# A state-space block with a feed-forward layer: the B and C biases move into ScalarE's copy, and the order of all engines is laid anew

### What is the reference?

```python
x_path, z = split(layernorm(x) @ W_in.T); x_path = silu(x_path)
ssm = x_path @ W_x.T                             # 16 of B, 16 of C, dt_in, lam_in
Bn = rmsnorm(ssm[..., :16]   + B_bias, B_norm_w)
Cn = rmsnorm(ssm[..., 16:32] + C_bias, C_norm_w)
dt = softplus(dt_in * W_dt + b_dt); lam = sigmoid(lam_in)
Br, Cr = rope(Bn, angles), rope(Cn, angles)      # angles = cumsum(mean(dt)) * softplus(freqs)
dA = exp(A * dt)
u  = (1 - lam) * dt * dA * Bx_prev + lam * dt * Bx    # Bx = Br * x_path
h  = dA * h + u                                  # scan over time
y  = (sum(h * C, -1) + x_path * D) * silu(z)
x  = x + layernorm(y @ W_out.T)
x  = x + layernorm(ffn(layernorm(x)))
```

### What was edited?

Three things. The biases of B and C are loaded as one column of 34 values (two zeros for dt and lambda), and ScalarE's copy out of the PSUM bank becomes an activation with that column as bias; on GpSimd the addition falls away, the square is taken from `ssm` itself, the multiplication by the factor reads `ssm`, and `s_bc`, which lets DVE overwrite `ssm`, is raised behind that multiplication. In tile 2 DVE takes the product of pair 2 in place of pair 3. And the steps and banks of nearly all tasks are other ones.

```diff
-DVE_PAIRS = ((4,), (1, 6), (3, 5, 6), (1, 6))
+DVE_PAIRS = ((4,), (1, 6), (2, 5, 6), (1, 6))
 FILLS = (
-    ("lw0", -3, 1), ("lq0", -3, 2), ("lw1", -2, 1), ("lq1", 0, 2), ("lw2", 5, 1), ("lq2", 4, 2), ("lw3", 14, 0),
-    ("lq3", 16, 0), ("wt0", -3, 0), ("wt1", 9, 0), ("wt2", 14, 2), ("wt3", 22, 1), ("gt0", 14, 1), ("gt1", 19, 0),
-    ("gt2", 27, 0), ("gt3", 38, 3), ("z0", 4, 0), ("z1", 6, 1), ("z2", 8, 0), ("z3", 7, 3), ("out0", 44, 2),
-    ("out1", 41, 3), ("xt0", -21, 2), ("xt1", -21, 1), ("px0", -20, 0), ("px1", -19, 1), ("px2", -19, 2),
+    ("lw0", -3, 1), ("lq0", -2, 2), ("lw1", -4, 0), ("lq1", 2, 2), ("lw2", 6, 1), ("lq2", 7, 2), ("lw3", 15, 1),
+    ("lq3", 17, 0), ("wt0", -1, 0), ("wt1", 9, 1), ("wt2", 14, 0), ("wt3", 21, 1), ("gt0", 14, 1), ("gt1", 20, 3),
+    ("gt2", 29, 3), ("gt3", 36, 2), ("z0", 4, 0), ("z1", 8, 1), ("z2", 8, 0), ("z3", 6, 3), ("out0", 42, 2),
+    ("out1", 41, 0), ("xt0", -21, 3), ("xt1", -20, 2), ("px0", -20, 0), ("px1", -19, 1), ("px2", -20, 3),
...
 ACT_AT = {
-    "ssm_rows": -17, "fac_x": -23, "fac_bc": -14, "fac_attn": 45, "fac_ffn": 46, "fac_hid0": 57, "fac_hid1": 67,
-    "fac_last0": 58, "fac_last1": 68, "norm_x": -23, "move_x": -21, "silu_x": -19, "lam": -13, "turned": -13,
-    "qdiag": -5, "soft": -16, "sines": -10, "rows": -8, "diag0": -4, "diag1": 0, "diag2": 5, "diag3": 2, "w0": -1,
-    "w1": 9, "w2": 16, "w3": 24, "g0": 15, "g1": 19, "g2": 28, "g3": 39, "silu_z": 8, "ffn_norm": 46, "move_h": 48,
+    "ssm_rows": -17, "fac_x": -22, "fac_bc": -14, "fac_attn": 43, "fac_ffn": 44, "fac_hid0": 58, "fac_hid1": 67,
+    "fac_last0": 59, "fac_last1": 68, "norm_x": -22, "move_x": -21, "silu_x": -18, "lam": -12, "turned": -13,
+    "qdiag": -6, "soft": -15, "sines": -9, "rows": -7, "diag0": -4, "diag1": -4, "diag2": -1, "diag3": 1, "w0": 0,
+    "w1": 9, "w2": 15, "w3": 22, "g0": 15, "g1": 20, "g2": 29, "g3": 38, "silu_z": 8, "ffn_norm": 45, "move_h": 48,
...
 DVE_AT = {
-    "x_stats": -23, "ssm": -16, "squares": -15, "cb": -8, "sums": -12, "cum": -11, "lambda": -7, "w0": -3, "q0": -2,
-    "w1": -2, "q1": 2, "w2": 6, "q2": 8, "w3": 15, "q3": 16, "blast": 17, "attn_sum": 45, "hid0": 57, "hid_out0": 58,
-    "hid1": 67, "hid_out1": 68, "last_sum0": 59, "last_sum1": 69,
+    "x_stats": -23, "ssm": -15, "squares": -14, "cb": -7, "sums": -12, "cum": -11, "lambda": -6, "w0": -2, "q0": -1,
+    "w1": -2, "q1": 3, "w2": 7, "q2": 8, "w3": 16, "q3": 18, "blast": 22, "attn_sum": 44, "hid0": 57, "hid_out0": 58,
+    "hid1": 67, "hid_out1": 68, "last_sum0": 60, "last_sum1": 69,
 }
 POOL_AT = {
-    "bc": -16, "scale_bc": -14, "angles": -10, "rope": -10,
+    "bc": -16, "scale_bc": -13, "angles": -10, "rope": -9,
 }
 SP_AT = {
-    "x": -33, "rows": -14, "pieces": -10, "blast": 17, "res": 47, "out": 78,
+    "x": -11, "rows": -11, "pieces": -7, "blast": 27, "res": 50, "out": 70,
 }
...
-        bc_bias_sb = sb("bc_bias_sb", [P, NS, 2])
+        row_bias = sb("row_bias", [NSSM, 1])
...
-                       (bc_bias_sb[:, :, :], bc_bias.partition_broadcast(P)),
+                       (row_bias[:, :], bc_bias),
...
             def move_ssm(c):
                 ps = after_full("r34", c)
                 w.wait_ge(s_rows_out, 16 * c)
-                read(e.copy(rows_sb[:, :], ps[0:NSSM, :]), "r34", c)
+                w.wait_ge(s_const, CONST)
+                read(e.activation(rows_sb[:, :], ps[0:NSSM, :], ACT.Identity, bias=row_bias[:, 0:1]), "r34", c)
...
             def norm_bc(c):
                 wait_read(w, "ssm", c)
-                bias = bc_bias_sb[:, :, :].rearrange("p n a -> p (n a)").unsqueeze(1).broadcast_to([P, NJ, 2 * NS])
-                flat = bc[:, :, :, :].rearrange("p j n a -> p j (n a)")
-                e.tensor_tensor(flat, ssm[:, :, 0:2 * NS], bias, ALU.add).then_inc(s_bc, 1)
-                w.wait_ge(s_bc, c + 1)
                 w.wait_ge(s_ncb, c)
-                e.tensor_tensor(bc_sq[:, :, :, :], bc[:, :, :, :], bc[:, :, :, :], ALU.mult).then_inc(s_bc_sq, 1)
+                flat = bc_sq[:, :, :, :].rearrange("p j n a -> p j (n a)")
+                e.tensor_tensor(flat, ssm[:, :, 0:2 * NS], ssm[:, :, 0:2 * NS], ALU.mult).then_inc(s_bc_sq, 1)
+
             def scale_bc(c):
                 w.wait_ge(s_rms, c + 1)
                 flat = bc[:, :, :, :].rearrange("p j n a -> p j (n a)")
+                raw = ssm[:, :, 0:2 * NS].rearrange("p j (n a) -> p j n a", a=2)
                 for a in range(2):
-                    ins = e.tensor_tensor(bc[:, :, :, a], bc[:, :, :, a],
+                    ins = e.tensor_tensor(bc[:, :, :, a], raw[:, :, :, a],
                                           rms[:, :, a:a + 1].broadcast_to([P, NJ, NS]), ALU.mult)
-                step(ins)
-                after_step()
+                ins.then_inc(s_bc, 1)
+                w.wait_ge(s_bc, c + 1)
```

More of the change, by code:

```diff
@@ L20 @@
 SCAN_TABLE = "natural_log_exp_and_others"
-DVE_PAIRS = ((4,), (1, 6), (3, 5, 6), (1, 6))
+DVE_PAIRS = ((4,), (1, 6), (2, 5, 6), (1, 6))
 FILLS = (
[4 rows of a table removed]
-    ("px3", -19, 0), ("prep_w", -20, 2), ("prep_bias", -9, 3), ("prep_mean", 2, 3), ("r34", -18, 3), ("dtp", -16, 1),
[4 rows of a table removed]
[4 rows of a table added]
+    ("px3", -19, 2), ("prep_w", -20, 2), ("prep_bias", -11, 3), ("prep_mean", 2, 3), ("r34", -18, 3), ("dtp", -16, 1),
[4 rows of a table added]
 )
@@ L43 @@
 PE_AT = {
-    "dn0": (54, 54, 54), "dn1": (63, 64, 65), "sq0": 55, "sq1": 66,
+    "dn0": (54, 54, 54), "dn1": (64, 64, 65), "sq0": 55, "sq1": 66,
 }
 ACT_AT = {
-    "ssm_rows": -17, "fac_x": -23, "fac_bc": -14, "fac_attn": 45, "fac_ffn": 46, "fac_hid0": 57, "fac_hid1": 67,
-    "fac_last0": 58, "fac_last1": 68, "norm_x": -23, "move_x": -21, "silu_x": -19, "lam": -13, "turned": -13,
[4 rows of a table removed]
+    "ssm_rows": -17, "fac_x": -22, "fac_bc": -14, "fac_attn": 43, "fac_ffn": 44, "fac_hid0": 58, "fac_hid1": 67,
+    "fac_last0": 59, "fac_last1": 68, "norm_x": -22, "move_x": -21, "silu_x": -18, "lam": -12, "turned": -13,
[4 rows of a table added]
 }
 DVE_AT = {
-    "x_stats": -23, "ssm": -16, "squares": -15, "cb": -8, "sums": -12, "cum": -11, "lambda": -7, "w0": -3, "q0": -2,
-    "w1": -2, "q1": 2, "w2": 6, "q2": 8, "w3": 15, "q3": 16, "blast": 17, "attn_sum": 45, "hid0": 57, "hid_out0": 58,
-    "hid1": 67, "hid_out1": 68, "last_sum0": 59, "last_sum1": 69,
+    "x_stats": -23, "ssm": -15, "squares": -14, "cb": -7, "sums": -12, "cum": -11, "lambda": -6, "w0": -2, "q0": -1,
+    "w1": -2, "q1": 3, "w2": 7, "q2": 8, "w3": 16, "q3": 18, "blast": 22, "attn_sum": 44, "hid0": 57, "hid_out0": 58,
+    "hid1": 67, "hid_out1": 68, "last_sum0": 60, "last_sum1": 69,
 }
 POOL_AT = {
-    "bc": -16, "scale_bc": -14, "angles": -10, "rope": -10,
+    "bc": -16, "scale_bc": -13, "angles": -10, "rope": -9,
 }
@@ L1779 @@
         "a_log": tiles(a["attn_A_log"]),
-        "bc_bias": np.stack([a["attn_B_bias"], a["attn_C_bias"]], 1),
+        "bc_bias": np.append(np.stack([a["attn_B_bias"], a["attn_C_bias"]], 1).ravel(), [0, 0]).astype(np.float32)[:, None],
         "bc_norm": np.stack([a["attn_B_norm_w"], a["attn_C_norm_w"]], 1),
```

### What does the profiler show before the change?

How to read it: one execution, slowest core, us unless ns; L and a number is a source line. 1 busy time by engine, 2 the same in 40 slices (tenths; PEclk the granted TensorE clock), 3 DMA queues, 4 the chain that set the end, 5 groups by cost and what they waited for, 6 DMA issues and landing times.

```text
span 2200.1 us, 35148 instructions
## 1 busy us (share of the span) xinstructions
PE 1979.2 (90%) x12514; PEld 1639.7 (75%) x12514; DVE 1869.2 (85%) x3161; ACT 1744.5 (79%) x3449; POOL 1918.3 (87%) x1204
## 2 busy tenths in 40 slices
PE   4686999999999999999999999999999999999887
PEld 2556687777868778786877878677787877778776
DVE  4878899898988989898897989989898998989871
ACT  4475797878888787887879788787888878788666
POOL 0699999898998989899898989989898998989960
PEclk8798999999999999999999999999999999999999
DMA  2304022040402204040220403013040310404000
GB/s 84 145 1 155 1 81 85 1 165 1 145 20 70 96 1 164 1 145 20 68 97 1 164 1 144 21 29 137 1 145 20 115 51 10 155 1 145 20 1 20
DMA packets 76159, 150.03 MB, mean 68 GB/s; under 512 B 16209, under 2 KB 42321, under 8 KB 75729
## 3 DMA queue, kind: packets, MB, share of 16 engines
q1 hardware_dynamic: 75984, 147.81, 19.5%
HBM read 138.34 MB, written 9.44 MB: 67 GB/s over the span
## 4 chain that ended last, share of the span: by engine, by line
POOL 32%; PE 23%; DVE 19%; ACT 17%; issue 7%; SPq 0%; DMA 0%; POOLq 0%; DVEq 0%; ACTq 0%
POOL ring L1628 17%; POOL ring L1635 13%; DVE ring L1254 10%; PE psum_y L617 5%; PE psum_f L498 5%; DVE psum_da L1254 3%; PE psum_f L632 3%; PE psum_da L601 2%; ACT dt L1015 2%; ACT psum_da L931 2%; ACT ring L931 2%; PE psum_f L671 2%; DVE ring L1262 1%; PE psum_f L485 1%; PE psum_f L539 1%
## 5 line engine op out<-in xcount | busy, mean ns | idle before, releaser
L1635 POOL TENSOR_TENSOR ring<-ring,bcb 128x1024 f32<-128x1024 f32 x384 | 906.9, 2368 | 123.9 <-DVE state L1266 121.9
L1628 POOL TENSOR_TENSOR ring<-ws_sb,bcb 128x1024 f32<-128x1024 f32 x384 | 908.7, 2373 | 9.9 <-DMA bcb<-rows 9.9
L931 ACT ACTIVATE psum_da<-dt,a_sb 128x512 f32<-128x512 f32 x768 | 514.6, 685 | 195.0 <-DVE ring L1254 148.1
L1254 DVE TENSOR_TENSOR_SCAN ring<-psum_da,state,ring 128x512 f32<-128x512 f32 x476 | 584.0, 1268 | 61.7 <-ACT psum_da L931 56.6
L617 PE MATMUL psum_y<-ident,ring 128*128 128x128 f32 x4096 | 529.0, 275 | 62.0 <-POOL ring L1635 61.7
L617 PEld LDWEIGHTS psum_y<-ident,ring 128*128 128x128 f32 x4096 | 467.3, 142 | 148.5 <-POOL ring L1635 104.4
L1254 DVE TENSOR_TENSOR_SCAN ring<-ring,state,psum_da 128x512 f32<-128x512 f32 x196 | 239.9, 1266 | 25.7 <-ACT ring L931 20.0
L1254 DVE TENSOR_TENSOR_SCAN psum_da<-psum_da,state,ring 128x512 f32<-128x512 f32 x196 | 251.3, 1282 | 4.6 <-POOL ring L1628 4.6
L661 PE MATMUL psum_f<-h_t,w_sb 128*128 128x256 f32 x1000 | 232.0, 382 | 11.0 <-DVE oms L1294 6.0
L671 PE MATMUL psum_f<-w_sb,wide 128*128 128x257 f32 x960 | 220.0, 382 | 0.4 <-issue 0.4
L661 PEld LDWEIGHTS psum_f<-h_t,w_sb 128*128 128x128 f32 x1000 | 183.8, 190 | 47.5 <-issue 10.6
(11 more groups left out here) (232 smaller groups left out, 3077.2 us busy)
## 6 DMA issues: line engine op xcount, KB each, us to landing
bcb<-rows SPq DMA_DIRECT2D x192, 512.0 KB, 6.0
bcb<-rows SPq DMA_DIRECT2D x64, 256.0 KB, 3.7
x_in<-x SPq DMA_DIRECT2D x17, 512.0 KB, 5.3
x<-x SPq DMA_DIRECT2D x15, 512.0 KB, 3.9
out<-x SPq DMA_DIRECT2D x15, 512.0 KB, 2.9
w_sb<-w SPq DMA_DIRECT2D x2, 1024.0 KB, 8.5
w_in_sb<-w_in SPq DMA_DIRECT2D x1, 1024.0 KB, 5.4
rows<-rows_sb SPq DMA_DIRECT2D x16, 64.0 KB, 1.6
```

Of the source, the lines that this page charges most:

```text
L931: e.activation(dst, dt_of(c, m), ACT.Exp, scale=a_sb[:, m, 2 * i + a:2 * i + a + 1]).then_inc(s_da, 1)
L1254: e.tensor_tensor_scan(dst, in0, in1, 0.0 if first(c) else state[:, m, n:n + 1], ALU.mult, ALU.add).then_inc(s_scan, 1)
L1628: e.tensor_tensor(ring[:, p % RING, :, :], wb, bcb[:, 2 * i:2 * i + 2, 0, :], ALU.mult).then_inc(s_u, 1)
L1635: e.tensor_tensor(ring[:, p % RING, :, :], ring[:, p % RING, :, :], bcb[:, 2 * i:2 * i + 2, 1, :], ALU.mult).then_inc(s_p_pool, 1)
```

### How long did it take before?

| | before |
|---|---|
| median of 3 runs | 2199.79 us (2198.55 to 2200.21) |
| profiled execution: time, span | 2201.9 us, 2200.1 us |
| mean granted TensorE clock | 0.979 |
| busy TensorE matmul | 1979.2 us (90%) |
| busy GpSimd | 1918.3 us (87%) |
| busy DVE | 1869.2 us (85%) |
| busy ScalarE | 1744.5 us (79%) |
| chain that ended last, by engine | GpSimd 32% (L1628 17%, L1635 13%), TensorE 23%, DVE 19%, ScalarE 17%, issue 7% |

### Did it help?

The kernel now needs 1.8% less time.

| | before | after |
|---|---|---|
| median of 3 runs | 2199.79 us | 2161.8 us (2161.28 to 2161.97) |
| ratio to before | | 0.9822, 95% interval 0.9802 to 0.9841 |
| profiled execution: time, span | 2201.9, 2200.1 us | 2161.97, 2160.2 us |
| mean granted TensorE clock | 0.979 | 0.983 |
| busy GpSimd, DVE, ScalarE | 1918.3, 1869.2, 1744.5 us | 1910.2, 1862.0, 1734.5 us |

The change makes the kernel 38.0 us faster, where 18 were forecast. GpSimd is busy 8.1 us less in all; the other 30 us are time in which it used to wait.

What follows compares the result with a forecast made beforehand. The prediction took the kernel to be bound by its steady rhythm, 32 steps a chunk, in which GpSimd has least room. It summed 2199.8 - 5 (bias) - 13 (order) = 2182 us, range 2155 to 2204.

Steps and rivals of the forecast that it cites:

- the order's term: New order of steps on DVE, ScalarE and TensorE: a fifth of DVE's two waits, 65.9 us in all, saved, 13 us.
- two waits of DVE: DVE stood still ahead of GpSimd's long waits: 1.88 us for ScalarE's attention factors, 2.51 us for the lq3 matmul.
- The bias term: Bias addition removed from GpSimd: 0.51 us, 16 times, 8.2 us, of which 5 us counted; ScalarE's copy costing the same.
- The strongest way to slower: ScalarE's ffn factors wait for DVE's sum in the same step, 1.5 us in 15 chunks: 2214 us; slower 0.16.

### Why was the prediction right in direction and half in size?

The forecast was 2182 us, 2155 to 2204, as 5 us from the bias operation and 13 us from the new order. Measured were 2161.8 us: within the range and faster as forecast, but 38.0 us where 18 were summed. The main cause of the outcome is the new order, with the exchanged pair that it needs. With the addition left on GpSimd and only the orders and the pair changed, the kernel took 2164.71 us beside 2203.88 of before, a ratio of 0.9821 for the 0.9822 of the whole change.

The step that failed is the order's term. It was read from two waits of DVE, 1.88 us for the attention factors and 2.51 us for a matmul, and a fifth of their 65.9 us, 13 us, was counted; order and pair together gave 39. And it is not these waits that gave it. Relieving them alone in the old order, to 18.8 us, gave 4 us: step 17 of each chunk started 4.3 us earlier and step 18 only 0.3, since ScalarE had the next chunk's softplus, 6.0 us with its two table loads, ahead of the decays of step 18. ScalarE had hardly a pause in steps 13 to 17. The new order takes the factors, silu and softplus apart and puts the softplus behind those decays; step 18 starts at 68.4 us of the chunk for 74.8, and 2.1 us of that are left at the end of the chunk, 129.1 to 127.0. With the small scan below written as additions, and the softplus put back by one step with what feeds it, the kernel took 2238.59 us, where the old pair with these additions took 2163.73, and DVE waited 5.35 us ahead of step 18. So its place is shown to be needed, at some 75 us. That is more than the 2.1 us of a chunk, since the new order has also put work behind step 18: from there to the end of the chunk it takes 58.6 us, before took 54.3. With the softplus put back step 18 came 5.8 us late, and 5.2 of that were left at the end of the chunk. That the softplus alone makes the gain is not shown: moved later in the old order, with the two relieved waits, it gave 2236.55 us, and 2199.3 us with the pair. In both the small scan took back what step 18 had won, so they settle neither.

What the prediction did not see at all is the pair: DVE taking the product of pair 2 in tile 2 for pair 3 has no term in it. With the new order and the old pair the kernel took 2203.7 us, which is no gain. The cause is a small scan of DVE in step 20, of four columns with both inputs in SBUF. With the old pair GpSimd's multiply, released by DVE's own hand-over, started 0.02 us ahead of that scan in 14 of its 16 executions. There the scan took 2.35 us in place of 0.30, TensorE stood still 1.69 us for it, and step 23 started 3.1 us late. The scan alone accounts for 1.4 us of the 3.0 by which a chunk was longer; the other 1.6 came in the twelve chunks in which TensorE's granted clock fell to 1.2 GHz for 3.4 us or more within 2 us of that wait, and not in the two in which it stayed. With the scan written as four additions of one tensor input each, and the old pair, the kernel took 2163.73 us. So the pair is worth some 40 us in this order, and nothing that these runs show once that scan is out of the way. Alone in the old order it made the kernel slower, 2214.29 us.

The bias term, 5 of a possible 8.2 us, came as some 4 by itself (a ratio of 0.9981, 0.9973 to 0.999), but not by the argument given for it, so its size is luck. GpSimd was said to have least room and to decide in a third to two thirds of the time. It does not in a steady chunk: spared 0.51 us, it waited 4.14 us in place of 3.63 at the next hand-over, and the chunk took 129.0 us for 129.1. In the new order chunks are 127.0 us with either code. In the one profile 2.2 us are won ahead of the first scan and 1.7 in a chunk in which before had a lower clock, and 2.6 us are lost behind the last chunk's first scan; where the 4 us come from is open. A chain that runs through GpSimd for 32% of the span does not mean that a microsecond less on GpSimd shortens it, when a wait for the state stands behind every place where it could be saved.

The strongest way to slower, ScalarE's ffn factors in the same step as DVE's sum, was there and small: ScalarE waited 5.3 us for that in all, 0.20 us in a steady chunk, since the sum now starts early.

Two chunks of before were longer than the others, by 1.6 and 4.4 us, and both had a stretch at the lower clock. The second is the small scan over again: it took 2.37 us there, started with GpSimd's multiply, TensorE stood still 2.18 us for the late DVE in place of 0.90, and its granted clock was at 1.2 GHz for 6.8 us from about there (timelines of GpSimd and of DVE in before):

```profile
1453.05 2.37 POOL L1635 TENSOR_TENSOR ring<-ring,bcb 128x1024 f32<-128x1024 f32 x1
1453.06 2.37 DVE L1432 TENSOR_TENSOR_SCAN before<-ones,before,dt_sum 128x4 f32<-128x4 f32 x1
```

The same chunk took 132.9 us with only the bias moved and 131.7 with only the two waits relieved, with the same long scan, so it belongs to the old order and is not chance. The first, in which those two kernels took 129.0 and 128.8 us, may be the chance of that execution.

Open are how the moves of the new order share the 2.1 us of a chunk beyond the place of the softplus, and what the softplus's place is worth in the old order without the small scan.

### What carries over to other kernels?

In a loop of engines that hand over to each other, follow a wait to the engine that has hardly a pause ahead of it and ask what stands in front of the next thing it owes; to relieve the wait anywhere else only moves it by a step. Compare the duration of one small instruction over all its executions and between two kernels: a median of 2353 ns against a minimum of 227 was, with the lower clock behind it, the difference between two kernels 40 us apart, and no list of waits of DVE shows it, because it counts as busy. When chunks of the same work differ in length, look at the granted clock of each, and at what TensorE waited for just before it fell. A DVE instruction with two inputs in SBUF should not stand right behind the hand-over that releases a GpSimd multiply.

### What did the runs show of the hardware?

The small DVE scan (128x4, two inputs in SBUF) took 0.23 us alone and up to 2.41 us beside a GpSimd multiply (2.35 us, 128x1024), and ended 0.02 us behind it: started 0.02 us behind a multiply it took 2.35, started 2.12 us behind one in before it took 0.27, and 1.45 us behind one in before with the new pair 0.94. GpSimd's multiplies beside it kept their 2.34 to 2.38 us. That a tie of 0.02 us, made by the kernel's own semaphore, would repeat in 14 of 16 executions was not expected. Behind it TensorE's granted clock fell to 1.2 GHz in twelve of 14 chunks, after TensorE had stood still for 1.7 us; with a wait of 0.3 us at the same place it fell in none. The copy out of PSUM on ScalarE (34x512) took 0.57 us as a copy and 0.68 us as Identity with a bias, where the prediction held them equal.
